# Moving the unit table, the softmax and the last scatter into the middle block of a three-stage transformer kernel, with a third result buffer and another order of GpSimd's adds

## The diff under test

Into the middle block move: the last tile's scatter (GpSimd), the table of units (`make_units`), the softmax (`shift`, ScalarE's Exp, `weigh`), the store of the shares, and the load of unit 1's gate and up weights. The expert block now begins with the load of unit 0's rows and the transposes of the weights; the bias products of all four groups are made inside unit 0, where two groups were made before it. A third result buffer is laid over four small tiles of the first stage, so `evict` of a unit waits for the adds of the unit three before it instead of two. GpSimd adds unit u-2 between the gathers and the share copy of unit u, where it did so behind the share copy. Left out of the diff are declarations of tiles and semaphores that only move.

```diff
@@ -52,18 +52,16 @@
             return outer.enter_context(nc.sbuf_tensor(name, shape, F32))
 
         self.rows, self.mean, self.rstd = rows, mean, rstd
-        self.mem = sb("mem", [P, D])
+        self.space = sb("space", [P, 4, D])
+        self.mem, self.square, self.hn, self.memw = [self.space[:, i] for i in range(4)]
...
@@ -959,6 +957,13 @@
             experts_weights.load_gate_up(sp, 0, 0, expert=lambda u: 0)
             experts_weights.load_gate_up(sp, 0, 1, expert=lambda u: 0)
             experts_weights.load_down(sp, 0, expert=lambda u: 0)
+            sp.wait_ge(routing.tabled, routing.TABLED)
+            for half in range(2):
+                experts_weights.load_gate_up(sp, 1, half, expert=lambda u: sp.value_load(
+                    routing.unit_expert[0:1, u:u + 1], min_val=0, max_val=E - 1))
+            sp.wait_ge(routing.combined, 1)
+            sp.dma_start(routing.shares.rearrange("(t p) e -> p t e", p=P), routing.comb[:, :, :])\
+              .then_inc(routing.shares_stored, 16)
 
         @block.gpsimd
         def _(pool):
@@ -974,7 +979,7 @@
                 pool.wait_ge(s["xf"], t + 1)
                 pool.tensor_copy(routing.xf[:, t, 0:D], xf[:, :]).then_inc(routing.kept, 1)
 
-            for n in range(2, NTILE + 4):
+            for n in range(2, NTILE + 5):
                 if n < NTILE + 2:
                     for b in range(2):
                         both_squares(n - 2, b)
@@ -1067,6 +1072,8 @@
             ticks(act, [(4, routed), (1, transposed), (3, norm_mixed), (3, mixed), (3, turned), (1, projected(0)), (0, norm),
                         (4, split_pieces(act, experts_weights.gate_up_high)), (0, last_norm), (1, queries((0,))),
                         (3, norm_out), (1, projected(1)), (1, queries((1, 2)))], last_norm_end)
+            act.wait_ge(routing.weighed, 2)
+            act.activation(routing.comb[:, :, :], routing.comb[:, :, :], ACT.Exp).then_inc(routing.exp_done, 1)
 
         @block.vector
         def _(dve):
@@ -1223,6 +1230,9 @@
                         (3, turned), (1, projected(0)), (4, split_pieces(dve, experts_weights.gate_up_low)),
                         (2, squares(1)), (0, last_norm), (3, norm_out), (4, logit), (5, address),
                         (4, rank_sub), (1, projected(1))], lambda t, p: None)
+            routing.shift(dve)
+            routing.make_units(dve, ps_sq[0])
+            routing.weigh(dve)
 
         @block.tensor
         def _(pe):
@@ -1366,6 +1376,8 @@
             ticks(pe, [(4, routed), (1, transposed), (2, squares), (3, turned), (1, projected(0)),
                        (3, output), (1, queries), (4, logit), (5, position), (1, projected(1)),
                        (0, last_norm), (2, mix)], last_norm_end)
+            pe.matmul(ps_sq[0][:, 0:E], routing.every[:, :], routing.count[:, NTILE, :], start=True, stop=True)\
+              .then_inc(routing.totalled, 1)
...
@@ -1508,7 +1528,28 @@
 
     TABLED = 30
 
-    def make_units(self, dve, bank, total):
+    def shift(self, dve):
+        dve.tensor_reduce(self.best[:, :], self.logits[:, :, :], AX.X, ALU.max).then_inc(self.weighed, 1)
+        dve.wait_ge(self.weighed, 1)
+        dve.tensor_tensor(self.comb[:, :, :], self.logits[:, :, :], self.each(self.best), ALU.subtract)\
+            .then_inc(self.weighed, 1)
+
+    def each(self, x):
+        return x[:, :].rearrange("p (t o) -> p t o", o=1).to_broadcast([P, ROWS // P, E])
+
+    def weigh(self, dve):
+        dve.wait_ge(self.exp_done, 1)
+        dve.tensor_tensor(self.comb[:, :, :], self.comb[:, :, :], self.mask[:, :, :], ALU.mult)\
+            .then_inc(self.weighed, 1)
+        dve.wait_ge(self.weighed, 3)
+        dve.tensor_reduce(self.comb_sum[:, :], self.comb[:, :, :], AX.X, ALU.add).then_inc(self.weighed, 1)
+        dve.wait_ge(self.weighed, 4)
+        dve.reciprocal(self.comb_sum[:, :], self.comb_sum[:, :]).then_inc(self.weighed, 1)
+        dve.wait_ge(self.weighed, 5)
+        dve.tensor_tensor(self.comb[:, :, :], self.comb[:, :, :], self.each(self.comb_sum), ALU.mult)\
+            .then_inc(self.combined, 1)
+
+    def make_units(self, dve, bank):
...
-        dve.wait_ge(total, 1)
+        dve.wait_ge(self.totalled, 1)
...
@@ -1666,13 +1707,10 @@
                   for i in range(4)]
         xt_hi, xt_lo = halved[0:2], halved[2:4]
         x_raw = two("x_raw", [P, TQ, routing.WIDE])
-        y = two("y", [P, TQ, D])
+        y = two("y", [P, TQ, D]) + [norms.space]
         prod = two("prod", [P, TC])
         a_hi = two("a_hi", [P, NI, TC], F32R)
         a_lo = two("a_lo", [P, NI, TC], F32R)
-        best = sb("best", [P, NTILE])
-        comb = sb("comb", [P, NTILE, E])
-        total = sb("total", [P, NTILE])
...
@@ -1761,16 +1794,11 @@
                     for half in range(2):
                         weights.load_gate_up(sp, u + 2, half, expert)
 
-            load_bias(0, 0, lambda u: 0)
-            sp.dma_start(dnb[:, :], io["dnb"]).then_inc(dnb_landed, 16)
-            sp.wait_ge(routing.tabled, routing.TABLED)
-            for half in range(2):
-                weights.load_gate_up(sp, 1, half, expert)
             sp.wait_ge(routing.scattered, 16 * TOP * NTILE)
             load_x(0, 0, lambda u: 0)
+            load_bias(0, 0, lambda u: 0)
             load_x(1, 1, first_row)
-            sp.wait_ge(combined, 1)
-            sp.dma_start(routing.shares.rearrange("(t p) e -> p t e", p=P), comb[:, :, :]).then_inc(shares_stored, 16)
+            sp.dma_start(dnb[:, :], io["dnb"]).then_inc(dnb_landed, 16)
             schedule(unit)
             sp.wait_ge(out_stored, 16)
 
@@ -1784,14 +1812,13 @@
                     pool.wait_ge(added, additions(u))
                 for j in range(TILES[u]):
                     pool.indirect_dma_start(flat, bass.IndirectOffsetOnAxis(ap=token[u % 4][:, j:j + 1], axis=0),
-                                            y[u % 2][:, j, :], None, bounds_check=ROWS - 1, oob_is_err=False,
+                                            y[u % 3][:, j, :], None, bounds_check=ROWS - 1, oob_is_err=False,
                                             compute_op=ALU.add).then_inc(added, 16)
 
-            routing.scatter(pool, NTILE - 1)
             pool.memset(offered[:, :, :], 0.0).then_inc(offered_zero, 1)
             pool.wait_ge(offered_zero, 1)
             pool.wait_ge(routing.tabled, routing.TABLED)
-            pool.wait_ge(shares_stored, 16)
+            pool.wait_ge(routing.shares_stored, 16)
             for u in range(UNITS):
                 p = u % 2
                 pool.wait_ge(x_landed[p], 16 * (u // 2 + 1))
@@ -1804,6 +1831,10 @@
                     pool.indirect_dma_start(offered[:, j, :], None, routing.shares[:, :], bass.IndirectOffsetOnAxis(
                         ap=token[u % 4][:, j:j + 1], axis=0), bounds_check=ROWS - 1, oob_is_err=False)\
                         .then_inc(offered_landed, 16)
+                if u == 2:
+                    pool.wait_ge(out_stored, 16)
+                if u >= 2:
+                    add(u - 2)
                 e = pool.value_load(routing.unit_expert[0:1, u:u + 1], min_val=0, max_val=E - 1)
                 if u >= 2:
                     pool.wait_ge(s["y"], 2 * (u - 1))
@@ -1811,10 +1842,6 @@
                 pool.tensor_copy(share[p][:, 0:n].rearrange("p (t o) -> p t o", o=1),
                                  offered[:, 0:n, bass.ds(e, 1)])\
                     .then_inc(shared, 1)
-                if u == 2:
-                    pool.wait_ge(out_stored, 16)
-                if u >= 2:
-                    add(u - 2)
             for u in range(UNITS - 2, UNITS):
                 add(u)
             pool.wait_ge(added, additions(UNITS))
@@ -1831,13 +1858,13 @@
 
             def evict(u, p, d):
                 act.wait_ge(shared, u + 1)
-                if u >= 2:
-                    act.wait_ge(added, additions(u - 1))
+                if u >= 3:
+                    act.wait_ge(added, additions(u - 2))
                 need(act, "down", u, per=2, i=d)
                 n = TILES[u] // 2
                 for i in range(n):
                     j = n * d + i
-                    scaled = act.activation(y[p][:, j, :], ps_d[d][:, i * D:(i + 1) * D], ACT.Copy,
+                    scaled = act.activation(y[u % 3][:, j, :], ps_d[d][:, i * D:(i + 1) * D], ACT.Copy,
                                             scale=share[p][:, j:j + 1])
                 scaled.then_inc(s["y"], 1)
 
@@ -1882,8 +1909,6 @@
                         if there(u - 1):
                             evict(u - 1, 1 - p, 0)
 
-            act.wait_ge(ranked, 2)
-            act.activation(comb[:, :, :], comb[:, :, :], ACT.Exp).then_inc(exp_done, 1)
             for g in range(GROUPS):
                 act.wait_ge(ct_done, g + 1)
                 act.activation(comb_t[g], (ps_d + [ps_g[1], ps_u[1]])[g][0:E, :], ACT.Copy).then_inc(ct_copied, 1)
@@ -1898,27 +1923,6 @@
 
         @block.vector
         def _(dve):
```

(62 more changed lines are left out.)

## The computation

```python
x = x + xattn(ctx_1024, layernorm(x), ...)       # x: 32 x 64 x 256, so 2048 tokens of 256
x = x + latent_attn(layernorm(x), ...)
x = x + ffn(layernorm(x), ...)

def ffn(hidden_states, router_weight, router_bias, gate_up_proj, gate_up_proj_bias, down_proj, down_proj_bias):
    x = hidden_states.reshape(-1, D)              # D = 256, E = 8 experts, TOP_K = 4, inner width 512
    logits = x @ router_weight.T + router_bias
    topk_logits, topk_idx = jax.lax.top_k(logits, TOP_K)
    topk_w = jax.nn.softmax(topk_logits, axis=-1)
    combine = jnp.zeros((N, E)).at[jnp.arange(N)[:, None], topk_idx].set(topk_w)
    gate_up = jnp.einsum('nd,ejd->nej', x, gate_up_proj) + gate_up_proj_bias
    gate, up = jnp.split(gate_up, 2, axis=-1)
    gate = jnp.minimum(gate, SWIGLU_LIMIT)
    up = jnp.clip(up, -SWIGLU_LIMIT, SWIGLU_LIMIT)
    act = (up + 1.0) * gate * jax.nn.sigmoid(SWIGLU_ALPHA * gate)
    out = jnp.einsum('nei,edi->ned', act, down_proj) + down_proj_bias
    return jnp.einsum('ned,ne->nd', out, combine)
```

## Where the time went without the edit

| | before |
|---|---|
| median of 3 runs | 1291.15 us (1288.75 to 1298.34) |
| the profiled execution | 1293.67 us, its span 1292.0 us |
| TensorE busy | 1190.3 us, 92% |
| VectorE, ScalarE, GpSimd busy | 922.2, 833.8, 380.3 us |
| share of the chain by `r_shares` gathers (DMA) and adds to the output (GpSimd) | 4% and 6% |
| granted TensorE clock 830 to 840 us, 840 to 880, 880 to 900, 900 to 950 | 0.80, 0.50, 0.56, 0.97 |
| TensorE busy 850 to 880 us (a stretch of 30 us) | 6.7 us |
| TensorE busy 1260 to 1292 us (the last 32 us) | 5.3 us |

### One profiled run, no edit

The page is one execution under the profiler, slowest core; times in us unless marked ns, Lnnn a source line. Parts: engine busy times, 40 slices in busy tenths (PEclk is TensorE's granted clock), DMA queues, the critical chain, the costliest instruction groups (busy, mean ns, idle before and its releaser), DMA issues. The chain is left out here.

```text
span 1292.0 us, 24415 instructions
## 1 busy us (share of the span) xinstructions
PE 1190.3 (92%) x7917; PEld 1071.1 (83%) x7917; DVE 922.2 (71%) x1652; ACT 833.8 (65%) x1465; POOL 380.3 (29%) x413
## 2 busy tenths in 40 slices
PE   7999999999999999999788999927999999999991
PEld 6989999999999999998677787725789889988981
DVE  1477778777777777776647777743888888888880
ACT  2367877878777787787545554412677767777761
POOL 2000000000000000000022445552176667676765
PEclk9999999999999999999989999956999999999996
DMA  4598998889989966565110111112565566565643
GB/s 167 171 273 237 250 246 244 254 236 250 253 240 248 241 191 206 179 185 155 28 50 18 42 41 49 49 62 73 172 173 162 150 150 171 149 157 158 163 93 34
DMA packets 103989, 205.77 MB, mean 159 GB/s; under 512 B 18665, under 2 KB 45553, under 8 KB 103922
## 3 DMA queue, kind: packets, MB, share of 16 engines
q1 hardware_dynamic: 81010, 166.78, 41.9%
q0 software_dynamic: 22912, 38.17, 15.4%
HBM read 164.93 MB, written 42.12 MB: 160 GB/s over the span
## 5 line engine op out<-in xcount | busy, mean ns | idle before, releaser
L495 DVE TENSOR_TENSOR n_lo<-n_raw,n_hi 112x1024 fp32r<-112x1024 f32 x128 | 156.3, 1221 | 15.4 <-ACT n_hi L370 15.2
L633 PE MATMUL ps_m<-v_hi,w_hi 128*128 128x256 f32 x512 | 150.6, 294 | 4.6 <-DVE w_lo L500 4.6
L500 DVE TENSOR_TENSOR w_lo<-ps_v,w_hi 128x512 fp32r<-128x512 f32 x128 | 87.7, 685 | 88.5 <-ACT w_hi L382 88.5
L1455 POOL DMA_DIRECT2D r_xs<-a_bias_row x40 | 24.5, 612 | 413.0 <-PE ps_s L600 413.0
L633 PE MATMUL ps_m<-v_lo,w_hi 128*128 128x256 f32 x512 | 145.1, 283 | 0.0
L633 PE MATMUL ps_m<-v_hi,w_lo 128*128 128x256 f32 x512 | 145.1, 283 | 0.0
L1786 POOL DMA_INDIRECT out<-e_y,e_token x80 | 135.3, 1692 | 32.3 <-issue 26.0
L600 PE MATMUL ps_s<-halves,g_hi 128*128 128x404 f32 x512 | 141.4, 357 | 0.2 <-DVE halves L490 0.2
L370 ACT ACTIVATE n_hi<-n_raw 112x1024 fp32r<-112x1024 f32 x128 | 135.0, 1055 | 1.4 <-DMA n_raw<-ctxN 1.4
L490 DVE TENSOR_TENSOR halves<-stage,halves 128x1616 fp32r<-128x1616 f32 x64 | 117.8, 1840 | 15.4 <-ACT halves L363 15.4
L1861 ACT ACTIVATE stage<-e_ps_u,e_gub 128x512 f32<-128x512 f32 (+1 forms) x96 | 59.2, 617 | 101.4 <-PE e_ps_u L2030 55.4
(11 more groups left out here) (280 smaller groups left out, 3334.5 us busy)
## 6 DMA issues: line engine op xcount, KB each, us to landing
stage<-ctxT SPq DMA_DIRECT2D x64, 808.0 KB, 6.6
n_raw<-ctxN SPq DMA_DIRECT2D x64, 448.0 KB, 5.8
n_raw<-ctxN SPq DMA_DIRECT2D x64, 384.0 KB, 6.9
e_gu_raw<-gu SPq DMA_DIRECT2D x48, 512.0 KB, 4.2
r_xs<-a_bias_row POOLq DMA_DIRECT2D x40, 514.0 KB, 4.6
e_dn_raw<-dn SPq DMA_DIRECT2D x24, 512.0 KB
e_x_raw<-r_xs SPq DMA_DIRECT2D x16, 514.0 KB, 4.4
rows<-ws_w SPq DMA_DIRECT2D x4, 1024.0 KB, 7.0
```

The costliest lines, as they stand in the source:

```text
L495: dve.tensor_tensor(n_lo[b][:, :, :], n_raw[c % 2][:, :, b, :], n_hi[b][:, :, :].bitcast(F32), ALU.subtract).then_inc(n_lo_done, 1)
L500: dve.tensor_tensor(w_lo[c % 2][:, :, :, b, :].rearrange("p h k q -> p k h q"), ps_v[b][:, :].rearrange("p (k h q) -> p k h q", k=CT, h=2) ...
L633: mm = pe.matmul(ps_m[:, 0:D], x[:, h, k, :, :], y[:, ft, :], start=c == 0 and h == 0 and k == 0 and i == 0, stop=c == CH - 1 and h == 1 a ...
```

## Expected

TensorE was taken to bound the expert block between the seams, with GpSimd lagging at the end; 5 us at the seam and 8.4 us at the end, together 13 us, gave 1278 us, 8 times in 10 between 1271 and 1286.

## Timing with the edit

Run time went down by 0.58%.

| | before | after |
|---|---|---|
| median, same chip | 1290.99 us (8 runs, 1288.13 to 1298.34) | 1284.01 us (8 runs, 1277.43 to 1286.60) |
| ratio | | 0.9942, 95% interval 0.9920 to 0.9963 |
| span of the profiled execution | 1292.0 us | 1280.4 us |
| TensorE busy | 1190.3 us | 1185.0 us |
| GpSimd busy | 380.3 us | 383.6 us |

The change makes the kernel 0.6% faster: 7.0 us by the medians. The runs of after spread over 9 us. One of the 13 runs of the kernel before with which the last two experiments are compared took 1513.68 us at a granted clock of 0.74 and is left out of their ratios.

What follows compares the result with a forecast made beforehand.

Steps and rivals of the forecast that it cites:

- 5 us at the seam: Between middle and expert block: moved scatter and bias products together save 5 us, between 2 and 9.
- TensorE bounds the middle of the expert block, so freeing GpSimd gives nothing there.: Expert block between the seams: TensorE busy 99.06 of 100 us, so freeing GpSimd of waits buys nothing by itself.
- At the end the adds of unit 21 start 8.4 us earlier relative to their data, by the order alone.: Kernel end: adds ahead of the share copy let unit 21's adds start at about 1255.2, not 1263.6; 8.4 us less.
- The expert block's transposes start 4 us earlier.: Seam: last scatter runs beside table and softmax, both end near 866; transposes near 871.4, 4 us earlier.
- The half-speed bias products are only moved, worth one wait of 1 us.: Ahead of unit 0: bias products move into it, clock stays at half for some time; one saved wait, about 1 us.
- feared to delay its splits: Unit 0: four bias groups delay VectorE's splits, some 20 us lost at the seam, 1303 us; slower by over 1%: 0.04.
- Nothing is lost behind the seam.: Expert block behind the seam: the prediction had no term for a loss there between seam and end.

Runs made afterwards that it cites:

- the last two experiments: Unit 2's rows loaded ahead of the output store: in the changed kernel with two result buffers, 1273.57 us; in the kernel before, 1292.06 us.
- the seam moves alone: The changed kernel with GpSimd's old order (adds behind the share copy) and two result buffers put back: 1286.55 us, ratio 0.9957 against the kernel before.

## Review

### Why the prediction was right in its direction, and too high in its gain

The main cause of the outcome: the change gains 10.0 us at the seam and 7.4 us at the end by the traces, and gives 9.5 us back behind it, almost all in unit 1 of the expert block, where TensorE stands for 8.11 us until unit 2's rows have landed behind the 2048 KB store of the output, and then makes products at half clock for about 5 us (before, it did so there for about 3). With only these rows loaded ahead of the store the changed kernel took 1273.66 instead of 1284.01 us; the same edit made no difference to the kernel before (1292.06 against 1292.28 us).

The prediction was 1278 us, between 1271 and 1286, as a sum of 5 us at the seam and 8.4 us at the end. Measured were 1284.01 us, 7.0 us less than before instead of 13. That this lies inside the range is partly luck: at the seam two errors of opposite sign, 5 us gained that were not forecast and 9.5 us lost that were not, cancel in part.

- **TensorE bounds the middle of the expert block, so freeing GpSimd gives nothing there.** Right: TensorE was busy 99.06 of 100 us there before and 98.90 after, while GpSimd's waits for its gathers fell from 47.1 to 2.8 us.
- **At the end the adds of unit 21 start 8.4 us earlier relative to their data, by the order alone.** Right in mechanism and nearly in size. The first add of unit 21 came 9.87 us after the start of ScalarE's last eviction of its result before and comes 1.65 us after it now, 8.2 us less; of that 7.4 us reach the end, since the first add now takes 2.25 instead of 1.63 us and the next unit follows after 10.8 instead of 10.2 us. With only GpSimd's order put back the kernel took 1291.05 us against 1284.01, 7.0 us more. The third buffer has no part in it: with two buffers the adds start 1.64 us after the evict.
- **The expert block's transposes start 4 us earlier.** This step was too high. Counted from the last `r_index`, VectorE's addresses for the last tile's rows, which stands ahead of all that was moved, they start after 17.5 us instead of 19.7: 2.2 us earlier. Scatter, table and softmax overlapped as forecast (scatter to 862.2 us, softmax to 860.9), but the gap between the blocks was taken as 5.25 us and was 7.26 us. The changed block also ends with a store and two weight loads of SyncE; whether those lengthen the gap was not tried.
- **The half-speed bias products are only moved, worth one wait of 1 us.** This step failed. From the first transpose to unit 0's first product the time fell from 16.6 to 7.6 us, while unit 0, now with four bias groups, grew only from 21.6 to 22.9 us. The prediction kept the half clock as long as before, wherever the work stood. It lasted about 22 us from the first transpose before (to 897.3) and about 12 after (to 882), so all four bias groups ran at full speed: 1.99 us for eight products, where the two groups ahead of unit 0 took 3.77 and 3.75. VectorE's additions of the bias, feared to delay its splits, did not: a wait of 2.67 us of TensorE for VectorE at unit 1 went instead. The first bias group and the first product of unit 1, before and then after:

```profile
879.72 3.77 PE L2053 MATMUL e_ps_d<-e_dnb,e_y 8*128 8x256 f32 x8 [0.68 <-ACT e_y L1889]
...
913.72 0.73 PE L2030 MATMUL e_ps_g<-halves,e_gu_hi 128*128 128x512 f32 x2 [2.67 <-DVE halves L1943]
```

```profile
883.33 1.99 PE L2052 MATMUL e_ps_d<-e_dnb,e_y 8*128 8x256 f32 x8
...
900.04 0.74 PE L2029 MATMUL e_ps_g<-halves,e_gu_hi 128*128 128x512 f32 x2
```

- **Nothing is lost behind the seam.** This step was silently assumed and failed, and it is the larger miss. Before, unit 2's rows landed at 916.7 us and TensorE turned them at 918.2: 1.5 us to spare. SyncE's store and load, and TensorE's transposes, before:

```profile
906.61 0.40 SPq L1758 DMA_DIRECT2D out<-rows  x1
907.82 1.71 SPq L1748 DMA_DIRECT2D e_x_raw<-r_xs  x1
...
918.16 0.60 PE L2014 MATMUL e_ps_x<-ident,e_x_raw 128*128 128x128 f32 x4
```

Counted from the last `r_index` in each trace, the change brings TensorE's need forward by 11.3 us (62.4 to 51.1) and the store, which waits for the last bias group, by only 1.5 us (50.9 to 49.4), because the bias groups that stood ahead of unit 0 are now made inside it. The rows land at 911.2 us, TensorE wants them at 903.1. The range's "2 to 9" for the seam had no term for that.

So at the seam 5 us were forecast by a sum whose parts were wrong in both directions: 10.0 gained instead of 5, and 9.5 lost instead of 0. By the medians the seam moves gave 5.0 us with two buffers and 0.5 us with three, GpSimd's old order each time. The traces put 2 us of that difference ahead of unit 1, on the place in unit 0 at which the clock came back to full speed (before 880 us in one, within 884 to 888 in the other). From the last `r_index` to unit 1's first product the three profiles with two buffers took 45.2, 45.0 and 44.9 us, those with three 48.0, 47.3 and 47.9. In all three with three buffers TensorE waited for unit 0's rows ahead of unit 0 (0.62, 0.91 and 1.31 us), and full clock came to stay 12 to 13 us after the first transpose; in all three with two buffers it did not wait, and full clock came to stay after 5 to 6 us. Why the rows landed later with three buffers is open, as the instructions up to there are the same; with the rows loaded first, two and three buffers took 1273.57 and 1273.66 us, so a cost of the third buffer is not borne out.

On the rows behind the store: the Trainium skill, page "DMA: Bandwidth & Descriptors", section "Queues, rings and completion order", states that each of the 16 DMA engines takes the descriptors of one issuing queue in ring order. The trace agrees: issued 1.2 us behind the store, 257 KB took 8.6 us to land, where 514 KB of unit 0's rows, issued 7 us behind the nearest store or weight load, took 4.2 us, and the same 257 KB issued ahead of the store took 3.4 us. The late issue has its share too: the load stood behind the store in SyncE's program as well, and so was held until the last bias group was done. By an estimate from these figures that is 2.9 us of the wait of 8.1 us, and the store's transfer is the other 5.2; no run separates them.

### What to carry to other kernels

A stage that starts earlier needs all its inputs earlier. For every transfer that lands shortly before its use, look at what stands in front of it in the same queue and what that waits for; a large store with a late condition does not belong ahead of a small load that is wanted next.

When one engine's in-order work ends the kernel, place work that needs only finished data between a gather and its first use. Here that hid the landing of the gathers and was worth 6.6 and 7.0 us, although the engine is not the bottleneck for most of the time.

### What the runs showed of the hardware that was not expected

The granted clock after the same idle stretch came back at different places: about 22 us after the first transpose before the change, about 12 us after it with the change, and about 5 us after it (871.3 us, 0.91 granted from 876 to 880 us) with the seam moves alone, though the instructions in front were the same in the last two. What differed in front was a wait of 0.62 us for unit 0's rows, which the full change had and the seam moves alone had not. In all six profiles of changed kernels the early return goes with no such wait and the late one (12 to 13 us) with a wait of 0.62 to 1.31 us; that the wait causes it was not tried. At half speed (1.2 GHz) six products of a unit take 2.6 to 2.7 us from start to start, at full speed (2.4 GHz) 1.4 to 1.5 us, so this alone moves an execution by some microseconds. The Trainium skill, page "TensorE: Matmul & The Clock Gate", section "What's actually happening", states that the number of matmuls at the low clock varies from run to run of the same kernel; the eight runs of after, from 1277.43 to 1286.60 us, fit that, but only one of them has a trace. The two changed kernels without the second idle stretch in unit 1 spread over 2.4 and 3.5 us in 4 runs each; the seam moves alone, which have that stretch, spread over 3.8 us in 4, so the runs do not show that it causes the spread.
